# Reordering VectorE's slot around top-k selection in a two-layer transformer kernel

**Profile.** The page is one execution under the profiler, slowest core; times in us unless marked ns, Lnnn a source line. Parts: engine busy times, 40 slices in busy tenths (PEclk is TensorE's granted clock), DMA queues, the critical chain, the costliest instruction groups (busy, mean ns, idle before and its releaser), DMA issues. The chain is left out here.

```text
span 4388.3 us, 72054 instructions
## 1 busy us (share of the span) xinstructions
PE 3341.1 (76%) x23376; PEld 2601.4 (59%) x23376; DVE 3318.2 (76%) x9003; ACT 2507.3 (57%) x5468; POOL 1515.3 (35%) x3759
## 2 busy tenths in 40 slices
PE   2378887778667888877767888778776788877787
PEld 1256665656555666655655666656554566656566
DVE  5977788895587887889378778888828877888861
ACT  1266667665256666676326666666623666676652
POOL 2254434431244443333114444433212544334310
PEclk8577777677767777776767777677776677776777
DMA  3000000000000000000000000000000000000000
GB/s 106 1 1 4 4 4 4 1 2 5 3 4 1 4 4 4 4 2 1 5 3 4 4 4 1 4 4 3 2 6 3 1 4 4 4 4 1 2 2 3
DMA packets 23915, 24.89 MB, mean 6 GB/s; under 512 B 6278, under 2 KB 22679, under 8 KB 23450
## 3 DMA queue, kind: packets, MB, share of 16 engines
q1 hardware_dynamic: 13198, 12.11, 1.0%
q10 hardware_dynamic: 10252, 7.38, 0.6%
HBM read 15.30 MB, written 4.19 MB: 4 GB/s over the span
## 5 line engine op out<-in xcount | busy, mean ns | idle before, releaser
L931 ACT ACTIVATE signs<-scores,limit 128x256 bf16<-128x256 f32 (+6 forms) x896 | 743.4, 830 | 249.4 <-POOL limit L1082 100.0
L1260 DVE MAX8 tops<-rest 128x8 f32<-128x256 f32 (+6 forms) x896 | 741.7, 828 | 31.4 <-DVE rest L1253 0.3
L939 ACT ACTIVATE probs<-ring 128x512 f32<-128x512 f32 (+3 forms) x768 | 373.6, 486 | 367.4 <-PE ring L690 337.2
L1082 POOL TENSOR_SCALAR limit<-sums,step_size,limit 128x1 f32<-128x1 f32 x448 | 191.6, 428 | 1093.7 <-ACT signs L931 1093.7
L689 PE MATMUL ring<-qT,kT 128*128 128x128 bf16 x2304 | 421.6, 263 | 165.5 <-issue 108.3
L810 PE MATMUL ring<-xgT,w 128*128 128x128 f32 x2048 | 435.9, 345 | 46.7 <-ACT o_part L888 44.1
L1209 DVE TENSOR_SCALAR_CACHE_REDUCE scores<-sring 128x512 f32<-128x512 f32 (+3 forms) x768 | 401.0, 544 | 41.0 <-PE sring L663 37.6
L690 PE MATMUL ring<-identb,drop 128*128 128x128 bf16 x2304 | 424.6, 264 | 0.0
L689 PEld LDWEIGHTS ring<-qT,kT 128*128 128x128 bf16 x2304 | 280.6, 122 | 238.0 <-issue 211.6
L931 ACT ACTIVATE signs<-scores,first_limit 128x256 bf16<-128x256 f32 (+6 forms) x448 | 371.1, 828 | 64.6 <-DVE scores L1209 14.5
L1253 DVE SCALAR_TENSOR_TENSOR rest<-scores,limit 128x256 f32<-128x256 f32 (+6 forms) x448 | 395.7, 883 | 10.3
(11 more groups left out here) (200 smaller groups left out, 7484.2 us busy)
## 6 DMA issues: line engine op xcount, KB each, us to landing
w<-in_W ACTq DMA_DIRECT2D x2, 2048.0 KB, 11.0
X<-in_x SPq DMA_DIRECT2D x32, 128.0 KB, 2.0
out<-X SPq DMA_DIRECT2D x32, 128.0 KB, 1.7
down_rows<-in_W_con ACTq DMA_DIRECT2D x1, 1024.0 KB, 5.9
up_rows<-in_W_expT SPq DMA_DIRECT2D x1, 1024.0 KB, 11.8
w_qkv<-in_WqkvT SPq DMA_DIRECT2D x1, 768.0 KB
down_tree<-in_down_tree ACTq DMA_DIRECT2D x1, 512.0 KB
up_tree<-in_up_tree SPq DMA_DIRECT2D x1, 512.0 KB
```

The costliest lines, as they stand in the source:

```text
L931: nc.scalar.activation(signs[:, 0:width], scores[:, n % NS, 0:width], ACT.Sign, bias=at, scale=-1.0, accum_out=sums[:, n % NR, j:j + 1]).t ...
L939: nc.scalar.activation(probs[:, ex[0] % NP, 0:cw], ps[:, 0:cw], ACT.Exp, scale=1.0 / SCALE)\
L1260: nc.vector.max(tops[:, i:i + 8], left).then_inc(s["dve_step"], 1)
```

**Starting point.**

- median of 3 runs: 4387.65 us (4386.82 to 4396.51)
- profiled execution: 4390.08 us, span 4388.3 us, granted TensorE clock 0.716
- TensorE (PE) busy: 3341.1 us, 76%
- VectorE (DVE) busy: 3318.2 us, 76%
- ScalarE (ACT) busy: 2507.3 us, 57%
- GpSimd (POOL) busy: 1515.3 us, 35%
- L1260 MAX8, VectorE: x896, mean 828 ns
- L1253 subtraction above the limit, VectorE: x448, mean 883 ns
- L1263 MATCH_REPLACE8, VectorE: x448, mean 809 ns
- L1209 score copies, VectorE: x768, mean 544 ns

**Task.**

```python
# layer 0 attention: 16 heads of 16, rotated and decayed queries and keys
scores = (einsum(qh_re, kt_re) + einsum(qh_im, kt_im)) / sqrt(dh)      # "bihk,bjhk->bhij"
scores = where(tril, scores * exp(log_decay), -inf)
attn = softmax(scores)
vals, _ = top_k(attn, ceil(0.0487 * N))            # N = 1024: 50
masked = attn * (attn >= vals[..., -1:])
attn = masked / maximum(masked.sum(-1), 1e-9)
x = x + einsum(attn, v) @ Wo
# layer 0 feed-forward: butterfly(gelu(butterfly(LN(x) @ W_exp) + up_bias)) @ W_con
# layer 1 attention: linear (elu + 1), causal by running sums, then layer norm
# layer 1 feed-forward: 8 experts, gate picks one per token
```

**Patch.** VectorE's slot becomes: first part of selection (`find_near`), flag, stages, rest of selection, late stages, copy of scores. The register load of the flag, which stood between the subtraction and the first maximum, now stands behind `find_near` and the stages. TensorE computes the scores of head n + 5 behind the flag's sum and the middle stages. ScalarE's norms stand behind its exponentials and last count; GpSimd corrects the first two counts and forms the negated maxima ahead of its stages. There are four score buffers, no longer five.

```diff
--- before.py
+++ after.py
@@ -53,7 +53,7 @@
 PV_LAG = LAG + 1
 COPY_AHEAD = 4
 S_AHEAD = COPY_AHEAD + 1
-NS = COPY_AHEAD + 1
+NS = COPY_AHEAD
 NR = 12
 NM = 5
 NP = 4
@@ -858,8 +858,6 @@
                             values_direct(n - PV_LAG)
                         elif own and second_of_pair(n - PV_LAG):
                             values_pair(n - PV_LAG)
-                        if own and 0 <= n + S_AHEAD < HEADS:
-                            score(n + S_AHEAD)
                         if own and 0 <= n - LAG < HEADS:
                             score_turned(n - LAG)
                         if own and H <= n + 1 < HEADS:
@@ -868,6 +866,8 @@
                             middle(r, t)
                         for q, t in qstages_at(n, own):
                             q_middle(q, t)
+                        if own and 0 <= n + S_AHEAD < HEADS:
+                            score(n + S_AHEAD)
                         for r, t in stages_at(n, own, older):
                             last(r, t)
                         for q, t in qstages_at(n, own):
@@ -991,7 +991,6 @@
                     for n in slots(own, older):
                         for head, j in (counts_in(n, 0) if own else []):
                             count(head, j)
-                        norms(n)
                         if own and n % G == 0 and 0 <= n - G < HEADS:
                             h0 = n % H - G if n % H else H - G
                             copy(qT[MAX_ROW:MAX_ROW + 2, (n - G) // H % 2, h0:h0 + G, :],
@@ -1002,6 +1001,7 @@
                             exps(n - LAG)
                         for head, j in (counts_in(n, 1) if own else []):
                             count(head, j)
+                        norms(n)
                         for r, t in stages_at(n, own, older):
                             middle(r, t)
                         for q, t in qstages_at(n, own):
@@ -1116,16 +1116,17 @@
                             nc.gpsimd.tensor_tensor(X[:, t % XR, :], X[:, t % XR, :], y1[:, :], ALU.add).then_inc(s["x3_ready"], 1)
 
                     for n in slots(own, older):
+                        for head, j in (counts_in(n, 0) if own else []):
+                            correct(head, j)
+                        if own and 0 < n + COPY_AHEAD <= HEADS and (n + COPY_AHEAD) % G == 0:
+                            negate(n + COPY_AHEAD - 1)
                         for r, t in stages_at(n, own, older):
                             stage(r, t)
                         for q, t in qstages_at(n, own):
                             if q == 0:
                                 qstage(q, t)
-                        for half in range(2):
-                            for head, j in (counts_in(n, half) if own else []):
-                                correct(head, j)
-                        if own and 0 <= n + COPY_AHEAD < HEADS and (n + COPY_AHEAD) % G == G - 1:
-                            negate(n + COPY_AHEAD)
+                        for head, j in (counts_in(n, 1) if own else []):
+                            correct(head, j)
                         for r, t in stages_at(n, own, older):
                             late(r, t)
                         for q, t in qstages_at(n, own):
@@ -1236,7 +1237,7 @@
                                 linked(nc.vector.match_replace(out=left, in_to_replace=tops[:, 8 * r:8 * r + 8], in_values=src,
                                                                imm_value=TAKEN))
 
-                    def select(n):
+                    def find_near(n):
 
                         t, r = n // H, n % NR
                         width = (t + 1) * P
@@ -1244,23 +1245,24 @@
                         if t == 0:
                             dve.wait_ge(s["copied"], copied_upto(n))
                             largest(n, link, ROUNDS)
-
+                        else:
+                            dve.wait_ge(s["limit_set"], counted_upto(n, COUNTS - 1))
+                            link(nc.vector.scalar_tensor_tensor(left, sc, limit[:, r, 2:3], sc, ALU.is_gt, ALU.subtract, reverse1=True))
+                            for i in range(0, WINDOW, 8):
+                                link(nc.vector.max(tops[:, i:i + 8], left))
+                                if i + 8 < WINDOW:
+                                    link(nc.vector.match_replace(out=left, in_to_replace=tops[:, i:i + 8], in_values=left, imm_value=TAKEN))
+
+                    def select(n):
+
+                        t, r = n // H, n % NR
+                        width = (t + 1) * P
+                        sc = scores[:, n % NS, 0:width]
+                        if t == 0:
                             link(nc.vector.tensor_scalar(thr[:, 0:1], tops[:, TOPK - 1:TOPK], MASK / 2, None, ALU.max))
                         else:
-                            dve.wait_ge(s["limit_set"], counted_upto(n, COUNTS - 1))
-
-                            steps[0] += 1
-                            nc.vector.scalar_tensor_tensor(left, sc, limit[:, r, 2:3], sc, ALU.is_gt, ALU.subtract, reverse1=True)\
-                              .then_inc(s["dve_step"], 1)
                             dve.wait_ge(s["drained"], far_item[0])
                             off_by = dve.value_load(far_rows[0:1, r:r + 1].bitcast(mybir.dt.int32))
-                            dve.wait_ge(s["dve_step"], steps[0])
-                            for i in range(0, WINDOW, 8):
-                                steps[0] += 1
-                                nc.vector.max(tops[:, i:i + 8], left).then_inc(s["dve_step"], 1)
-                                if i + 8 < WINDOW:
-                                    dve.wait_ge(s["dve_step"], steps[0])
-                                    link(nc.vector.match_replace(out=left, in_to_replace=tops[:, i:i + 8], in_values=left, imm_value=TAKEN))
                             with dve.If(off_by > 0):
                                 dve.sem_clear(s["redo_step"])
                                 dve.wait_ge(s["dve_step"], steps[0])
@@ -1366,10 +1368,10 @@
                             last.then_inc(s["drained"], 1)
 
                     for n in slots(own, older):
+                        if own and 0 <= n < HEADS:
+                            find_near(n)
                         if own and H <= n < HEADS:
                             fetch_far(n)
-                        if own and 0 <= n + COPY_AHEAD < HEADS:
-                            copy_scores(n + COPY_AHEAD)
                         for r, t in stages_at(n, own, older):
                             stage(r, t)
                         for q, t in qstages_at(n, own):
@@ -1382,6 +1384,8 @@
                         for q, t in qstages_at(n, own):
                             if q == 2:
                                 qstage(q, t)
+                        if own and 0 <= n + COPY_AHEAD < HEADS:
+                            copy_scores(n + COPY_AHEAD)
                     if own:
                         take_mixed()
 
```

**Effect.** New time over old: 1.0318, so slower.

The changed kernel takes 4532.98 us (median of 4 runs, 4529.09 to 4538.22), beside 4392.08 us for the kernel before in the same comparison: a ratio of 1.0318, 95% interval 1.0300 to 1.0337. That is 141 us slower.

The account below looks back on a forecast made before the run. No engine bounds alone: VectorE and TensorE, each busy 76%, mostly wait for each other. Terms -120 - 50 + 20 + 20 + 70 = -60 us gave 4330 us, range 4210 to 4450 us.

Parts of the forecast that it names:

- The engines and the place of the gain: VectorE and TensorE, each busy 76%, mostly wait for each other; selection needing nothing from TensorE can go ahead of VectorE's waits.
- The size of the gain: At the head of VectorE's slot: 120 us less waiting for the far flag, 50 us less for two residual products.
- The late copy: Scores copied last in VectorE's slot: TensorE's late score waits 20 us more, ScalarE's later first count adds 20 us.
- The norms: Order of the chain of norms, later on VectorE but no longer blocking ScalarE's counts: taken as even.
- The bare load: Flag's register load and branch uncovered on VectorE: 0.25 us a head, 112 us over 448 heads, about 70 us counted.
- The way to the other side: Bare load and branch take 0.6 us in nearly every slot, 269 us against 170 saved: 4527 us at worst; slower 0.32.

**Why the prediction was wrong.**

The prediction said faster, 4330 us in a range of 4210 to 4450 us; the change made the kernel 141 us slower, 4533 us.

**The main cause.** Two losses stand against one gain. The gain is the hoist: the first part of selection put at the head of VectorE's slot, ahead of its waits. The larger in every sequence of steps measured is the late order: the copy of scores moved to the end of VectorE's slot, TensorE's scores late, ScalarE's norms and GpSimd's stages behind other work. Added to the hoist it costs 125 us (4349.47 us without it, 4471.05 us with it, in both the register load and branch covered, that is, run under the second maximum; 44 us under and 82 us over the kernel before of its own comparison), and added where the load is already bare 99 us (42 and 141 us over; 4434.61 and 4532.98 us); alone, with the selection left whole, it costs 170 us (4558.94 us). The smaller is the register load and branch that lost their cover: 59 us in the new order and 85 us in the old one, both with the second maximum moved along. The 99 and 85 us are too close to be told apart by the noise; the 125 and 59 us are not. The gain is 44 us in the old order and 88 us in the late one.

The forecast was 60 us faster and the outcome 141 us slower, 201 us apart. With the hoist taken first, 126 of them are gain that did not come (170 counted, 44 measured) and 85 are the late order (40 counted, 125 measured), less 11 us for the bare load (70 counted, 59 measured), within rounding. With the late order taken first it is the late order that misses most, by 130 us, and the gain by 82 us. So two steps of the sum failed, and neither is small.

**The engines and the place of the gain: right.** The prediction said that VectorE and TensorE wait for each other and that selection needs nothing from TensorE, so it can fill VectorE's waits. With that hoist alone the kernel took 4349.47 us, a ratio of 0.9902 (0.9886 to 0.9919).

**The size of the gain: wrong.** It counted 120 us of the waits for the flag and 50 us of those for the residual products, 170 us in all; 44 us came with the hoist alone. In that kernel the flag's waits went from 145.6 us in 75 to 110.0 us in 47, and the residual waits from 258.7 to 256.1 us. The step that failed compared the mean wait, 1.9 us, with 3.35 us of hoisted work and took the shorter as filled. Another wait grew by nearly as much as the flag's fell: VectorE's wait for a product of the second layer's attention (line 785) rose from 51.9 us in 9 to 82.4 us in 32. Why is argued and not shown: both engines wait for each other, and where VectorE comes to the flag later, it has also given its own results to TensorE later. TensorE's waits agree with that: for the score copy from 105.0 to 128.8 us, for the fetched flag from 66.0 to 79.1 us.

**The late copy: wrong.** The prediction gave TensorE's wait for the copy 20 us more and ScalarE's later start 20 us more. In the changed kernel TensorE's wait for the copy rose from 105.0 to 248.7 us, and VectorE's waits for scores from 37.6 to 118.4 us; ScalarE's wait for the copied scores rose only from 14.5 to 24.7 us. No row stood behind the 40 us. TensorE has two PSUM banks for scores. With tiles of more than 512 keys a head takes both, so it can't start the scores of head n + 5 before VectorE has copied the first half of head n + 4, now the last thing in VectorE's slot n. Of the 144 us that TensorE's wait grew, 106 us stand ahead of the first half of such heads (54.3 us before, 160.0 us after). With the selection left whole and everything else of the new order, the kernel took 4558.94 us, 170 us slower, with a wait for the copy of 381.0 us. TensorE's place in the order matters as well: with the load covered, the score put behind TensorE's last stages took 4432.3 instead of 4471.05 us, and TensorE's wait for the copy fell from 256.1 to 119.9 us.

One spot of the changed kernel shows how the two engines hold each other up. The flag's sum takes one of the two PSUM banks that TensorE also needs for a product in two halves. Timeline of the changed kernel (start us, duration us, idle before in brackets):

```profile
1612.78 0.16 PE L697 MATMUL dring<-one,far 128*1 128x1 bf16 x1
1613.00 1.15 PE L774 MATMUL dring<-qT,kT 16*128 16x128 f32 x8
1613.21 0.69 DVE L1210 TENSOR_SCALAR_CACHE_REDUCE scores<-sring 128x512 f32<-128x512 f32 x1
...
1617.80 0.15 DVE L1226 COPY far_rows<-dring 1x1 f32<-1x1 f32 x1
1617.87 0.67 DVE L1325 TENSOR_TENSOR scratch<-dring,keep 128x512 f32<-128x512 f32 x1
1618.00 2.07 PE L774 MATMUL dring<-qT,kT 16*128 16x128 f32 x8 [3.85 <-DVE far_rows L1226]
...
1620.10 0.69 DVE L1325 TENSOR_TENSOR scratch<-dring,keep 128x512 f32<-128x512 f32 x1 [1.56 <-PE dring L774]
...
1620.71 0.23 DVE L1282 SCALAR_TENSOR_TENSOR pick<-place,rank_at,tops 128x16 f32<-128x16 f32 x1
```

The flag was summed at 1612.78 us, but VectorE copied scores and ran the hoisted selection first, and fetched it at 1617.80 us. TensorE's second half waited 3.85 us for that bank, and VectorE then waited 1.56 us for the second half: both engines lose time in one handover. Over the whole kernel VectorE's wait for this product is 33.9 us before, 36.4 us with the hoist alone, 85.2 us with the late order and no hoist, and 84.6 us in the changed kernel. So it comes with the late order and not with the hoist. How much of the total this one bank costs was not tried.

**The norms: wrong.** The prediction put the later norms at nothing. With the load covered, putting back the orders of ScalarE and GpSimd alone gave 4423.66 instead of 4471.05 us, and TensorE's wait for the norm fell from 228.3 to 116.3 us. Against the kernel before of each comparison that is 51 us, part of the 125 us of the late order. Whether ScalarE or GpSimd carries it was not tried.

**The bare load: near in the sum, wrong in its size per head.** The prediction saw that load and branch lose their cover, and charged 0.25 us a head and 70 us in all. The cost in all is 59 to 85 us. Per head, 0.61 us of idle time were added where the load was moved directly behind a long maximum in the old order (290.6 us over 448 heads, against 16.6 us before). The 0.25 us were too low by the trace of the kernel before itself: the load's own record lasts 303 ns in the median and the branch's 56 ns. The prediction had taken one step of 0.12 us behind a covering maximum for a sign that the branch was as long as its cover; the idle time there is 0.04 us in the mean of 448 heads, and in that head the branch's record ended long before the maximum did.

Nor do load and branch stand bare in every head of the changed kernel, as the prediction had it. Where the flag's copy is the last operation ahead of the pick, VectorE sits idle for 0.68 us (78.8 us in 116 heads); in 106 of the 448 heads no wait is listed ahead of the pick. There a stage that stands between flag and pick runs above load and branch, as in the timeline above, where a stage of 0.69 us starts at 1620.10 us and the pick follows at 1620.71 us with no gap. The mean, (192.9 - 31.4) / 448 = 0.36 us against the kernel with the load covered, mixes such heads. So the term came out near for reasons that offset each other: more per bare head, fewer bare heads, and of the added idle time, 274, 162 and 141 us in three pairs of kernels, only 141, 59 and 85 us reached the end.

The Trainium skill, "Advanced Engine Details and Errata", "Control Flow Timing", gives a compare-and-branch about 108 ns. The branch's record here is 56 ns, about half of that, and the measurement decides, though the record does not hold the gap behind the branch. Load and branch records together, 0.36 us, leave 0.29 us of the 0.65 us of idle time in the gaps around them.

**The way to the other side.** The prediction named the bare load as the strongest way to a slower kernel, at 4527 us if it took 0.6 us a head and nearly every slot paid. The time came out there and 0.61 us a head was measured in the old order, but the mechanism of that time is another: the bare load cost 59 to 85 us and not 269 us, the gain was 44 us and not 170 us, and the late order cost the rest. The agreement of 4527 and 4533 us is chance.

**What to carry to other kernels.**

Work hoisted ahead of a wait can lose its gain when a result that the waiting engine owes to others comes later in the same move: here the hoist alone gained 44 us, and the late order, with the copy that TensorE waits for at the end of the slot, gave that back two to three times over. A wait that has left the list says little about what filled it: the flag's wait fell from 145.6 to 30.0 us in a kernel that was 170 us slower and hoisted nothing. When an operation is moved, look also at what ran hidden under it: a register load and a branch leave no busy rows, but the trace has their durations by source line, and their cover can be seen in the idle time before the next operation. One maximum left right ahead of them saves 59 to 85 us here. When several moves come as one change, time the corners: the single costs (170 us for the late order, 141 us for the bare load, -44 us for the hoist, 267 us in all) do not add up to the 141 us of the whole.

**What the runs showed of the hardware.**

A wait, a register load from SBUF and a branch on VectorE, with nothing above them, took 0.61 us more a head behind a maximum that had been awaited, nearly as much as a maximum over 128x512 (0.69 us). The load's record is 303 ns of that and the branch's 56 ns, the same within 1 ns in every kernel measured here. A maximum of 0.41 to 1.21 us issued right ahead of them leaves 31.4 us of idle time in 448 heads, 0.07 us each; a stage that runs above them hides them as well: in 106 heads of the changed kernel no idle time is listed there.

274 us of idle time added to an engine that is busy 76% cost the kernel 141 us. Behind the hoist, 141 us of it (165.6 less 24.6) cost 85 us, and in the new order 162 us cost 59 us. In these three pairs between 0.36 and 0.60 of a small repeated cost reached the end; the rest fell into waits that were there already.
